# Weighing the slots for chunks of row maxima by TensorE's work less VectorE's other work

**Profile.** One profiled execution on the slowest core, in us unless ns is written; L12 is line 12 of the kernel. 1 busy time (PEld: TensorE's weight loads), 2 busy tenths in 40 slices (PEclk: granted clock), 3 DMA queues, 4 the chain that ended last, 5 costly groups with the idle time before them and its releaser, 6 DMA issues.

```text
span 2622.7 us, 60667 instructions
## 1 busy us (share of the span) xinstructions
PE 2366.6 (90%) x18299; PEld 1320.0 (50%) x18363; DVE 1812.2 (69%) x7946; ACT 1730.0 (66%) x2872; POOL 1780.1 (68%) x2141
## 2 busy tenths in 40 slices
PE   2899999999989889999999999988999999999898
PEld 1344444444448764544545445444444444444597
DVE  4788888888843357667777677767888888888232
ACT  2477777778756545556565655656777777777665
POOL 7679898989545654445445445556889898984465
PEclk9999999999989998999999999998999999999899
DMA  2243434333333364655646656423343443432342
GB/s 77 73 95 81 103 87 99 92 92 93 79 102 98 109 149 106 132 121 112 136 106 130 125 110 132 104 49 80 79 100 93 93 93 91 102 78 62 119 122 77
DMA packets 221731, 261.22 MB, mean 100 GB/s; under 512 B 25428, under 2 KB 193306, under 8 KB 211936
## 3 DMA queue, kind: packets, MB, share of 16 engines
q1 hardware_dynamic: 208432, 226.96, 38.3%
q0 software_dynamic: 12544, 29.47, 3.3%
q10 hardware_dynamic: 432, 0.92, 0.1%
HBM read 173.54 MB, written 84.49 MB: 98 GB/s over the span
## 4 chain that ended last, share of the span: by engine, by line
PE 62%; DVE 10%; issue 9%; ACT 6%; DMA 4%; SPq 3%; POOL 3%; DVEq 0%; POOLq 0%; ACTq 0%
PE ps_pv L1277 14%; PE ps_max L1255 13%; PE ps_scores L1237 11%; DVE masked L1534 7%; PE ps_mix L1150 5%; PE ps_mix L1156 4%; PE ps_scores L1324 4%; PE ps_scores L1334 4%; PE ps_scores L1240 3%; DMA qstack<-mT 3%; PE ps_mix L1146 3%; ACT probs L911 3%; SPq L571 1%; ACT rot L936 1%; SPq L556 1%
## 5 line engine op out<-in xcount | busy, mean ns | idle before, releaser
L1534 DVE CUSTOM_DVE_ANT_0 masked<-ps_max,con 128x512 bf16<-128x512 f32 (+3 forms) x3072 | 1395.5, 487 | 469.9 <-PE ps_max L1255 446.0
L911 ACT ACTIVATE probs<-ps_scores 128x1024 f32<-128x1024 f32 x960 | 972.0, 1019 | 406.8 <-PE ps_scores L1240 234.2
L1255 PE MATMUL ps_max<-kstack,qstack 112*128 112x512 bf16 (+3 forms) x3072 | 772.7, 307 | 76.5 <-DVE mx L1534 70.7
L702 POOL TENSOR_SCALAR_AFFINE_SELECT probs<-probs 128x512 f32<-128x512 f32 x768 | 477.9, 637 | 403.2 <-ACT probs L911 401.4
L1237 PE MATMUL ps_scores<-qstack,kstack 113*128 113x512 bf16 (+3 forms) x3072 | 673.1, 301 | 58.9 <-ACT probs L911 42.8
L1277 PE MATMUL ps_pv<-probs,vones 128*18 128x512 f32 (+3 forms) x6144 | 529.8, 440 | 11.3 <-POOL probs L702 11.3
L1255 PEld LDWEIGHTS ps_max<-kstack,qstack 112*128 112x128 bf16 x3072 | 259.8, 99 | 541.8 <-DVE mx L1534 396.9
L1237 PEld LDWEIGHTS ps_scores<-qstack,kstack 113*128 113x128 bf16 x3072 | 281.0, 98 | 208.1 <-ACT probs L911 45.3
L1534 DVE DVE_READ_ACCUMULATOR2_ANT mx<- 128x1 f32 x3072 | 253.2, 82 | 0.4
L1240 PE MATMUL ps_scores<-qrope,krope 128*128 128x384 bf16 (+3 forms) x960 | 247.7, 295 | 0.0
L1277 PEld LDWEIGHTS ps_pv<-probs,vones 128*18 128x18 f32 x6144 | 123.3, 97 | 239.9 <-issue 200.3
(11 more groups left out here) (157 smaller groups left out, 3057.5 us busy)
## 6 DMA issues: line engine op xcount, KB each, us to landing
kstack<-k_dram SPq DMA_DIRECT2D x576, 64.0 KB
tok<-sorted_dram SPq DMA_DIRECT2D x76, 257.0 KB, 2.8
q_dram<-qparts SPq DMA_DIRECT2D x48, 384.0 KB, 2.6
k_dram<-kparts SPq DMA_DIRECT2D x48, 384.0 KB, 2.6
qstack<-q_dram SPq DMA_DIRECT2D x96, 192.0 KB
qstack<-r_dram SPq DMA_DIRECT2D x64, 256.0 KB
kstack<-r_dram SPq DMA_DIRECT2D x64, 256.0 KB
qstack<-q_dram SPq DMA_DIRECT2D x96, 128.0 KB
```

What stands on the lines that cost most here:

```text
L702: last = pool.affine_select(out=v, in_=v, compare_op=ALU.is_ge, fill=0.0, base=0, pattern=[[0, 4], [1, P]], channel_multiplier=-1)
L911: act.activation(probs[quad % 2][:, piece, :], ps_scores[c % 2][:, :], ACT.Exp, scale=s["scale"])\
L1255: last = pe.matmul(ps[:, k * width:(k + 1) * width], qstack[par][0:s["krows"], h + k, i * P:(i + 1) * P], kstack[par][0:s["krows"], h + k, ...
L1534: last = dve.tensor_tensor_reduce(masked[n % 2][:, k * width:(k + 1) * width], ps_max[n % 2][:, k * width:(k + 1) * width], const("mask")[ ...
```

**Starting point.**

- median of 3 runs: 2626.8 us (2622.66 to 2629.09)
- the profiled execution's own time: 2625.12 us
- its span: 2622.7 us
- PE busy: 2366.6 us (90%)
- DVE busy: 1812.2 us (69%)
- ACT busy: 1730.0 us (66%)
- POOL busy: 1780.1 us (68%)
- granted TensorE clock, mean: 0.98
- the chain that ended last: PE 62%, DVE 10%, issue 9%, ACT 6%

**Computes.**

```python
# 16 heads of 8; T = 512 tokens; 16 sequences
def ffn_ref(x):
    x = x + mla_attention(rmsnorm(x, norm1_w), Wq, Wdkv, Wuk, Wuv, Wo, ln_g, ln_b)  # softmax(causal(q k^T / sqrt(8))) v
    return x + moe(rmsnorm(x, norm2_w), gate_w, gate_b, W1, b1, W2, b2)              # argmax of 4 experts, relu MLP of 512
def attn_ref(x):
    c_kv = x @ W_kv_down
    scores = (q_heads @ k_heads^T + q_rope @ k_rope^T) / sqrt(8 + 32)
    w = softmax(causal(scores))
    return (w @ v).reshape(B, T, 128) @ W_o
x = x + 0.5 * ffn_ref(layernorm(x))
x = x + attn_ref(layernorm(x))
x = x + 0.5 * ffn_ref(layernorm(x))
```

**Patch.**

`work` had counted, in columns of T = 512, what TensorE does in each slot: 2T for scores, 4T, 4T or 2T for a piece of `pv`, 4T for a projection and 2T for a transpose. The new code takes 2T off the slot of each use that VectorE finishes (`out`, `rope`, `norm0`, `norm1`, `gate`, `rank`) and T off the slots of the links of the layer norms and, in the FFN kind, off slot 9, where VectorE scales the residual; no weight falls below T. Nothing else is changed: `LN_AT` and `LAT_AT` are defined ahead of the function with their old values.

```diff
+LN_AT, LAT_AT = -58, -47
+
+
 def spread_maxima(mix):
     work = [2 * T] * SLOTS
     for quad in range(QUADS):
         for at, n in zip(PV_SLOT, (4 * T, 4 * T, 2 * T)):
             work[(CHUNKS * quad + at) % SLOTS] += n
     for at, use in mix:
         projects = use in ("q", "k", "v", "out", "rope", "gate")
         work[at % SLOTS] += 4 * T if projects else 2 * T
+    other = dict(out=1, rope=1, norm0=1, norm1=1, gate=1, rank=1)
+    for at, use in mix:
+        if use in other:
+            work[at % SLOTS] -= 2 * T
+    for at in (LN_AT, LN_AT + 1) + ((LAT_AT, LAT_AT + 1, 29) if ("lat" in (use for _, use in mix)) else ()):
+        work[at % SLOTS] -= T
+    work = [max(n, T) for n in work]
     found = []
...
-X_AT, LN_AT = -60, -58
+X_AT = -60
...
-LAT_AT, LAT_VAR_AT, LAT_DONE_AT = -47, -45, -44
+LAT_VAR_AT, LAT_DONE_AT = -45, -44
```

**Forecast.** TensorE was taken to bound both attention kinds, its work unchanged. A longer slot 10 wait, 7 us over 32 batches, partly absorbed to about 4, plus nothing for MLA, gave 2630.5 us; 8 in 10 between 2617 and 2644.

**Effect.** The edit cost 1.0% of the run time.

The kernel after takes 2651.97 us (median of 4 runs, 2645.73 to 2654.5) against 2624.84 us before (median of 4 runs, 2622.66 to 2629.09): 27 us, or 1.03%, slower. The ratio is 1.0103, with a 95% interval of 1.0086 to 1.012.

A forecast was written before the change was run, and what follows sets the result against it.

The forecast's parts named there:

- TensorE bounds the stages and the change can only alter its waits: Both attention kinds: TensorE's matmul sum stays; only its waits change, 70.7 us for VectorE and 42.8 us for ScalarE.
- Chunk 15 of the FFN kind keeps its place in TensorE's order and costs nothing: FFN-kind attentions, slot 7 to 8: still between output projection and slot 8 scores; VectorE's sooner output addition delays nothing on TensorE.
- The scores of slot 10 wait 0.55 us where they waited 0.33, as one chunk less stands ahead of them: FFN-kind slot 10: the wait for slot 8's exponential grows by a chunk's issue, 0.22 us; 7 us over 32 batches.
- Chunks 17, 18 and 19 each fall one place behind: FFN-kind TensorE order: these chunks shift after chunk 16 falls behind the scores of slot 9; no separate cost given.
- Part of the 0.22 us is absorbed, so some 4 us are lost in the FFN kind: FFN-kind slot 10: a wait coming anyway absorbs part of the added wait, making the rise about 4 us, not 7.
- The MLA kind counts as nothing, plus or minus 4 us: MLA-kind attention, eight chunks moved: 3 us saved by lighter slots 5 to 7, as much lost at slots 3 and 19.
- The strongest way to the other side, that late reductions come sooner and a third of the 70.7 us of waits goes: All three stages: VectorE's late reductions come sooner and the exponential's wait is filled, giving some 2604 us; faster by over 0.3%: 0.15.

**Why the prediction was wrong.**

The prediction was 2630.5 us, between 2617 and 2644, most likely no change beyond 0.3% (chance 0.55). The kernel takes 2651.97 us, 1.03% slower, outside the range. The side was leaned to rightly (slower 0.30, faster 0.15), but the loss was forecast as 3.7 us and is 27.1.

**The main cause.** TensorE computes the row maxima in 44 chunks, in turn into one of two banks, and VectorE reduces each chunk before its bank is used again; each chunk lies in one of the 20 slots of a step. The new weights send chunk 16 from slot 9 to slot 10, which then holds four chunks. TensorE takes the fourth chunk of a slot behind that slot's projections, here behind the values projection, which in the FFN-kind stages takes 1.16 us. So chunks 19 and 20 are issued back to back after it, and chunk 21, which needs the bank of 19, comes before VectorE has reduced 19. With only this chunk moved in the FFN-kind stages, and all else as before, the kernel took 2644.56 us against 2625.23, and a step went from 42.80 to 43.54 us; with the chunk moved and TensorE's order in that slot changed so that the fourth chunk stands ahead of the projection, it took 2627.7 us against 2624.78. With the whole change but this chunk put back in both kinds it took 2623.76 us against 2624.78. For the MLA-kind stage, which gave some 5 to 7 of the 27 us, the cause is open.

- *TensorE bounds the stages and the change can only alter its waits.* Right. TensorE's busy time is 2364.3 us after and 2366.6 before, and its two waits (for VectorE ahead of maxima, for ScalarE ahead of scores) are 24.0 us more.
- *Chunk 15 of the FFN kind keeps its place in TensorE's order and costs nothing.* Right. Moved alone, the time was 2625.27 us against 2625.23.
- *The scores of slot 10 wait 0.55 us where they waited 0.33, as one chunk less stands ahead of them.* Right to the hundredth in the trace: the wait is 0.55 us. What it costs is 0.20 us a step: with chunk 16 in slot 10, but the fourth chunk of that slot taken ahead of the projection, the step was 43.01 us against 42.80.
- *Chunks 17, 18 and 19 each fall one place behind*, with no price on it. This is the step that failed. Chunk 19 fell behind the projection, and its round through the bank (1.42 us from its issue to that of chunk 21) no longer had the projection to hide behind; only chunk 20 and a piece of scores lay between, and chunk 21 started 0.96 us after the scores of slot 11, where it had been 0.43. It is 0.53 us a step (43.54 less 43.01), 17 us over 32 steps, more than twice the term that was counted. The durations could all be read before: some 0.6 us from TensorE's issue until VectorE's start, two starts 0.35 us apart for the two heads of such a chunk, and a read of 0.08 us. The order was worked out and not followed to the next use of the same bank.
- *Part of the 0.22 us is absorbed, so some 4 us are lost in the FFN kind.* With the fourth chunk ahead of the projection this term alone gave 2.9 us (interval -1 to 6), so it may be right, but it was a small part of the 19.3 us that the moved chunk costs in the FFN kind.
- *The MLA kind counts as nothing, plus or minus 4 us.* Most likely wrong: with the new weights in this kind alone the kernel took 2632.29 us against 2625.23, 7.1 us more by the medians, 1 to 8 by the interval. The sum set gains from lighter slots 5 to 7 against losses at slots 3 and 19. The gains did not come: TensorE's waits for VectorE ahead of maxima in this stage are 11.0 us before and 11.2 with the new weights. The shortest step rose from 47.29 to 47.52 us, 3 us over the 13 full steps, and some 0.1 us of the 0.23 lies behind the values projection. It is not the wait of the FFN kind: chunk 21 waits for VectorE in one MLA step, for 0.19 us. With chunk 16 put back in both kinds the loss in the total went, but the shortest MLA step was 47.54 us. What costs the rest, chunk 16 or the seven other moves of the kind, is open.
- *The strongest way to the other side, that late reductions come sooner and a third of the 70.7 us of waits goes.* It did not happen; the wait rose to 87.0 us. VectorE was not short of time where the new wait arose: it stood idle 0.63 us ahead of chunk 19, the very chunk whose reduction TensorE then waited for.

The Trainium skill, Perfetto Trace Analysis, section Optimization Strategy, says that the same gap repeating on the engine that should be saturated can mean that there is not enough SBUF or PSUM for the next tile, by the number of buffers or the size of tiles. The trace agrees in so far as the 0.37 us gap comes back in every step of the FFN-kind stages and is a wait for one of two banks; but it went with the two banks as they were, once the fourth chunk of slot 10 stood ahead of the projection (43.01 us a step), so here the order alone could mend it. A third bank was not tried.

**What to carry to other kernels.**

When a schedule moves small pieces that share two buffers, write out the order of the bounding engine and check for each piece what stands between it and the next use of its buffer: here the round took 1.42 us, and long work (a projection, or a piece of the product of probabilities and values) has to lie inside it. Weights that balance the sums of two engines' work over slots don't see this: here the same chunks in the same slot cost 19.3 us with the fourth behind a large piece of work, and 2.9 us with it ahead. A move by one slot in one chunk of 44 in two of the three stages was worth 0.7 to 0.8% of the time, so a change of a spreading rule is best read from the list of moved pieces, one by one.

**What was not expected.**

Costs of less than a microsecond repeat nearly to the hundredth in the commonest step of an FFN-kind stage: 42.80 us before, 43.54 with chunk 16 moved, 43.01 with chunk 16 moved and the fourth chunk of its slot taken ahead of the projection, 43.21 with chunk 16 moved and chunk 19 in the next slot. The commonest step in one profile told these runs apart better than the totals, whose single runs spread by 0.5% (2616.99 to 2631.24 us before). Single steps can be much longer (45.60 us once where 43.01 was common), and in the MLA-kind stage, where TensorE also waits 1.4 to 7.0 us for a DMA in kernels that leave that stage alone, the means told less. A wait that is pushed to another slot needn't vanish: with chunk 19 in slot 11, some 0.2 us of it came back at slot 12. And for the new weights in the MLA kind alone 5 to 9 us had been expected from a wait of chunk 21 for VectorE; 7.1 us were measured, but that wait was in one step only. A total that agrees doesn't show the mechanism.
